# An order of the first attention steps: the second query in a bank of its own, the last batch's inverse behind it

**Profile.** The page is one execution under the profiler, slowest core; times in us unless marked ns, Lnnn a source line. Parts: engine busy times, 40 slices in busy tenths (PEclk is TensorE's granted clock), DMA queues, the critical chain, the costliest instruction groups (busy, mean ns, idle before and its releaser), DMA issues.

```text
span 616.2 us, 10966 instructions
## 1 busy us (share of the span) xinstructions
PE 504.7 (82%) x3893; PEld 408.5 (66%) x3893; DVE 499.4 (81%) x978; ACT 362.0 (59%) x769; POOL 242.5 (39%) x208
## 2 busy tenths in 40 slices
PE   2017766799999999999669999999999999357893
PEld 1002323478788878888448999999999999223462
DVE  4999986599988888886638979989999899458894
ACT  3344435588887778776217556574565455437772
POOL 3253245644444445540653185442333510360012
PEclk9999888899999999999979999999999999788897
DMA  8300004000230000000269798899769751130001
GB/s 257 150 1 0 1 0 136 2 2 2 77 104 2 2 1 10 27 1 2 70 244 361 273 330 197 275 280 322 272 244 337 283 108 69 51 104 0 8 25 38
DMA packets 36531, 71.87 MB, mean 117 GB/s; under 512 B 5276, under 2 KB 21916, under 8 KB 36220
## 3 DMA queue, kind: packets, MB, share of 16 engines
q10 hardware_dynamic: 15280, 40.77, 20.0%
q1 hardware_dynamic: 18123, 22.26, 10.7%
q0 software_dynamic: 3072, 8.14, 5.2%
HBM read 66.03 MB, written 5.12 MB: 115 GB/s over the span
## 4 chain that ended last, share of the span: by engine, by line
PE 49%; DVE 30%; issue 7%; ACT 6%; DMA 3%; another core or an unknown queue 2%; SPq 1%; ACTq 1%; POOL 0%; DVEq 0%; POOLq 0%
PE pb L454 10%; PE pw L454 8%; PE sc L520 6%; PE pt L706 5%; PE po L454 5%; PE pb L706 4%; PE sc L706 4%; PE pt L531 3%; DVE areg L1341 2%; DVE areg L1723 2%; DVE areg L1325 2%; DVE areg L1323 2%; DVE areg L1312 1%; DVE rs L1779 1%
## 5 line engine op out<-in xcount | busy, mean ns | idle before, releaser
L1929 POOL TENSOR_TENSOR breg<-breg,con 128x512 f32<-128x512 f32 x36 | 46.9, 1302 | 89.6 <-ACT breg L956 89.6
L454 PE MATMUL pb<-areg,wreg 128*128 128x512 f16 x240 | 63.5, 406 | 14.3 <-ACT breg L956 13.0
L964 ACT ACTIVATE breg<-breg,mx 128x128 f32<-128x128 f32 (+1 forms) x128 | 56.7, 447 | 3.2 <-DVE mx L1467 3.2
L454 PE MATMUL pw<-areg 128*128 128x256 f16 x406 | 56.5, 273 | 1.4 <-DVE areg L1730 1.4
L1115 ACT CAST areg<-areg 128x512 f16<-128x512 f32 (+1 forms) x46 | 25.9, 565 | 49.3 <-DVE areg L1716 46.8
L706 PE MATMUL pb<-areg,wreg 128*128 128x128 f32 x448 | 52.7, 275 | 0.6 <-issue 0.6
L706 PEld LDWEIGHTS pb<-areg,wreg 128*128 128x128 f32 x448 | 51.3, 192 | 0.9 <-issue 0.8
L454 PEld LDWEIGHTS pb<-areg,wreg 128*128 128x128 f16 x240 | 22.9, 102 | 42.7 <-ACT breg L956 14.2
L706 PE MATMUL pt<-areg,wreg 128*128 128x128 f32 x424 | 49.9, 275 | 1.3 <-DMA wreg<-in_L_ffn_w 1.3
L706 PEld LDWEIGHTS pt<-areg,wreg 128*128 128x128 f32 x424 | 48.5, 192 | 1.6 <-DMA wreg<-in_L_ffn_w 1.5
L706 PE MATMUL sc<-areg,wreg 128*128 128x128 f32 x416 | 49.0, 275 | 0.0
(11 more groups left out here) (261 smaller groups left out, 1262.9 us busy)
## 6 DMA issues: line engine op xcount, KB each, us to landing
wreg<-in_L_ffn_w ACTq DMA_DIRECT2D x40, 896.0 KB
wreg<-in_L_ffn_w SPq DMA_DIRECT2D x14, 896.0 KB
ys_dram<-areg ACTq DMA_DIRECT2D x23, 128.0 KB
wreg<-in_L_ffn_wq SPq DMA_DIRECT2D x1, 2048.0 KB, 8.9
wreg<-in_L_ffn_wo SPq DMA_DIRECT2D x1, 2048.0 KB, 8.1
areg<-in_fside_BxSxS ACTq DMA_DIRECT2D x4, 256.0 KB, 5.7
x_in<-in_x SPq DMA_DIRECT2D x4, 256.0 KB, 4.3
h_dram<-areg SPq DMA_DIRECT2D x8, 128.0 KB
```

What stands on the lines that cost most here:

```text
L454: last = nc.tensor.matmul(bank, w(a), m(b), start=first and k == 0, stop=final and k == 2)
L964: last = nc.scalar.activation(pr[:, parity, b, o:o + w], pr[:, parity, b, o:o + w], ACT.Exp, bias=mx[:, parity, k:k + 1], scale=-1.0, accu ...
L1929: G.tensor_tensor(t2[:, parity, :].rearrange("p (b n) -> p b n", b=2), t2[:, parity, :].rearrange("p (b n) -> p b n", b=2), rope_sin.rearr ...
```

**Starting point.**

- three runs, us: 618.45, 618.65, 615.74 (median 618.45)
- profiled execution, us: 618.01, span 616.2
- share of the span busy: PE 82%, PEld 66%, DVE 81%, ACT 59%, POOL 39%
- 82.3 to 101.6 us: PE, DVE, ACT, POOL busy, granted clock: 13.49, 13.62, 8.93, 10.89 us; 0.82
- 101.6 to 126.5 us: 18.77, 14.91, 14.56, 15.73 us; 0.93
- 126.5 to 150 us: 23.48, 22.83, 20.16, 10.94 us; 1.00
- 602 to 616 us: 6.16, 5.40, 3.62, 3.10 us; 0.79

**Reference program.**

```python
def block_0(x):                     # x: (4, 256, 256), the first block
    # 1. two-way recurrence over the 256 positions, keys = values = fside
    a = a * decay + exp(k) * v      # numerator, and the same without v: denominator
    b = b * decay + exp(k)
    # both also in reverse; the ratio, times sigmoid(x) and a factor of cond: r
    # 2. attention
    h = rmsnorm(r, ln_w)
    q = (h @ wq).reshape(B, S, 16, 128)
    k = (h @ wk).reshape(B, S, 4, 128)
    v = (h @ wv).reshape(B, S, 4, 128)
    q, k = apply_rope(q, cos, sin), apply_rope(k, cos, sin)
    scores = where(causal, q @ k.T / sqrt(128), min)
    o = softmax(scores) @ v
    x1 = o @ wo + r
    # 3. 8 experts, the 2 best for each token
    h = rmsnorm(x1, ff_ln_w)
    out = sum_e gate_e * (silu(h @ w1[e]) * (h @ w3[e]) @ w2[e]) + x1
x = x + block_0(x)
# the second block: the recurrence again, then
y = down(fp8(silu(gate(fp8(x))) * up(fp8(x))))   # inner width 704
x = x + y
```

**Patch.** Query 0 stays in `pb[0]` and query 1 goes to `pb[1]`. Its product waits for the swap of the fourth key alone, and its rotation stands ahead of `invert(3)` and `mixing_ratio(3)`, which move from step 0 to step 1 on VectorE. The other side work is spread anew over steps 1 to 5: the low halves of the query weights over steps 2 and 3, the last batch's squares, inverse root and normalised rows in step 3, its hidden transposes in step 4 (into the bank `po`), then key 4 and values 6 and 7 in step 4, and keys 5, 6 and 7 in step 5 (key 6 in the bank `pw`). For keys 6 and 7 VectorE does the multiplication by the sine. At the end of the kernel the four filler products ahead of the last transposes are taken out, and ten instead of two follow the last round of the loop; in the expert stage one weight conversion on ScalarE moves ahead of a wait.

```diff
--- before.py
+++ after.py
...
-            "qkvhi_done qkvlo_done wohi_done wolo_done proj_done rope_done swap_done sin_done radd_done v_done vhi_done vlo_done "
+            "qkvhi_done qkvlo_done wohi_done wolo_done proj_done rope_done swap_done sin_done late_sin_done radd_done v_done vhi_done vlo_done "
             "score_done max_done exp_done recip_done norm_done pT_done pThi_done pTlo_done "
...
         def query_place(u):
-            return KVH + u + (0 if u < KVH else 2 if u == KVH else KVH)
+            return KVH + u + (0 if u <= KVH else 1 if u == KVH + 1 else KVH)
         def key_place(n):
-            return n if n < KVH else 2 * KVH + n - KVH + (n - KVH) // 2
-
-        KEYS_AT = {3: (4, 6, 5), 4: (6, 7, 7)}
+            return n if n < KVH else 2 * KVH + 1 if n == KVH else n + KVH + 2
+
+        def query_bank(u):
+
+            return pb[1] if u == 1 else pb[0]
+
+        def key_bank(n):
+
+            return pb[n % 2] if n < KVH else pw[:, :] if n == 6 else pb[1]
         def route_bank(i):
...
         def ratio_bank(b):
...
             return sc2[:, b % 2, :] if b < 3 else pw[:, :]
+
+        def hidden_bank(b):
+
+            return pt2[:, b % 2, :] if b < 3 else po[:, :]
         def within(u, lag):
...
                     for i in range(TT):
-                        last = nc.tensor.transpose(pt2[:, b % 2, c * S + i * P:c * S + (i + 1) * P],
+                        last = nc.tensor.transpose(hidden_bank(b)[:, c * S + i * P:c * S + (i + 1) * P],
                                                    xn[:, i * D + c * P:i * D + (c + 1) * P], ident)
...
-            def key_bank(n):
-
-                return pb[n % 2] if n < KVH else pb[1]
-
             def keys(n):
-                if n >= KVH:
-                    pe.wait_ge(s["swap_done"], key_place(n - 1) + 1)
+                if n == 6:
+                    pe.wait_ge(s["vlo_done"], NT)
+                elif n >= KVH:
+                    pe.wait_ge(s["swap_done"], {4: query_place(1), 5: key_place(4), 7: key_place(5)}[n] + 1)
                 elif n >= 2:
...
             def step(u, parity):
                 if within(u, 0):
-                    pe.wait_ge(s["swap_done"], query_place(u - 1) + 1 if u >= 1 else key_place(2) + 1)
-                    proj(None, pb[0], (u % H) * HD, u // H)
-                if u in (0, 1):
-                    keep_clock(sc2[:, 1, :], 4)
+                    if u <= 1:
+                        pe.wait_ge(s["swap_done"], key_place(2 + u) + 1)
+                    else:
+                        pe.wait_ge(s["swap_done"], query_place(u - 1 if u >= 3 else 0) + 1)
+                    if u == KVH:
+                        pe.wait_ge(s["qkvlo_done"], 3)
+                    proj(None, query_bank(u), (u % H) * HD, u // H)
+                if u == 0:
+                    keep_clock(sc2[:, 1, :], 6)
                 if u == 1:
...
                     values(4)
-                    pe.wait_ge(s["vlo_done"], KVH)
-                    ratio_transposes(3)
+                if u == KVH:
+                    pe.wait_ge(s["vlo_done"], 5)
+                    hidden_transposes(3)
                 if within(u, 2):
...
                     prob_transposes(u - 4, parity)
+                if u == 2:
+                    pe.wait_ge(s["vlo_done"], KVH)
+                    ratio_transposes(3)
+                if u == 3:
+                    pe.wait_ge(s["x0_ready"], B)
+                    values(5)
+                if u == 4:
+                    pe.wait_ge(s["hlo_done"], B)
+                    pe.wait_ge(s["hi_done"], B)
+                    keys(4)
+                    values(6)
+                    values(7)
                 if u == 5:
-                    pe.wait_ge(s["vlo_done"], NT)
+                    keys(5)
+                    keys(6)
+                if u == 6:
                     pe.wait_ge(s["swap_done"], key_place(KU - 1) + 1)
...
                     project_out(u - 6)
-                if u == 2:
-                    pe.wait_ge(s["x0_ready"], B)
-                    values(5)
-                    hidden_transposes(3)
-                    pe.wait_ge(s["qkvlo_done"], 3)
-                if u == 3:
-                    pe.wait_ge(s["hlo_done"], B)
-                    pe.wait_ge(s["hi_done"], B)
-                if u in KEYS_AT:
-                    first, value, second = KEYS_AT[u]
-                    keys(first)
-                    values(value)
-                    keys(second)
+                if u == 5:
+                    keys(7)
                 if u >= QU + 2:
...
                 down_quantised(i - 3)
-                keep_clock(pt2[:, 1, :], 2)
+                keep_clock(pt2[:, 1, :], 2 if i < NT - 1 else 10)
             inner_transposes(NT - 2)
             down_quantised(NT - 3)
-            pe.wait_ge(s["inner_ready"], NT)
-            keep_clock(pb[0], 4)
             pe.wait_ge(s["qtT_copied"], NT - 1)
...
                 for c in range(C):
-                    last = nc.scalar.activation(hT[:, 0, c, b * S:(b + 1) * S], pt2[:, b % 2, c * S:(c + 1) * S],
+                    last = nc.scalar.activation(hT[:, 0, c, b * S:(b + 1) * S], hidden_bank(b)[:, c * S:(c + 1) * S],
                                                 ACT.Copy, scale=wln[:, c:c + 1])
...
             def swap_key(n):
-                swap_halves(key_place(n), pb[n % 2] if n < KVH else pb[1], key_place(n) % 2)
+                swap_halves(key_place(n), key_bank(n), key_place(n) % 2)
             def v_high(n):
...
             def step(u, parity):
...
                     exponentials(u - 3, 1 - parity)
+                if u == 4:
+                    hidden_high(3)
                 if within(u, 4):
...
                 if within(u, 0):
-                    swap_halves(query_place(u), pb[0], query_place(u) % 2)
+                    swap_halves(query_place(u), query_bank(u), query_place(u) % 2)
+                if u == 5:
+                    swap_key(5)
+                    swap_key(6)
                 if within(u, 5):
...
                     v_high(4)
+                if u == 3:
                     squares(3)
-                if u == 2:
                     v_high(5)
                     normalise_rows(3)
-                    hidden_high(3)
-                if u in KEYS_AT:
-                    first, value, second = KEYS_AT[u]
-                    swap_key(first)
-                    v_high(value)
-                    swap_key(second)
+                if u == 4:
+                    swap_key(4)
+                    v_high(6)
+                    v_high(7)
+                if u == 5:
+                    swap_key(7)
                 if u in OUT_WEIGHTS_AT:
...
                     inner_high(n, parity, 1)
+                if n == MT - 2:
+                    w2_high(MT - 1, 1 - parity)
                 if n >= 1:
...
                     act.dma_start(ys_dram[(n - 1) * P:n * P, :], ysb[:, 1 - parity, :]).then_inc(s_y[1 - parity], 16)
-                if n == MT - 2:
-                    w2_high(MT - 1, 1 - parity)
                 if n >= MT - 1:
...
                 for c in range(C):
-                    last = V.scalar_tensor_tensor(hT[:, 1, c, b * S:(b + 1) * S], pt2[:, b % 2, c * S:(c + 1) * S], wln[:, c:c + 1],
+                    last = V.scalar_tensor_tensor(hT[:, 1, c, b * S:(b + 1) * S], hidden_bank(b)[:, c * S:(c + 1) * S], wln[:, c:c + 1],
                                                   hT[:, 0, c, b * S:(b + 1) * S], ALU.mult, ALU.subtract)
...
             def batches_of(x):
...
-            def times_sin(n):
+            def times_sin(n, done=s["sin_done"]):
...
                 V.tensor_tensor(batches_of(t2[:, n % 2, :]), batches_of(t2[:, n % 2, :]),
-                                rope_sin.rearrange("p (a n) -> p a n", a=1).to_broadcast([P, 2, S]), ALU.mult).then_inc(s["sin_done"], 1)
+                                rope_sin.rearrange("p (a n) -> p a n", a=1).to_broadcast([P, 2, S]), ALU.mult).then_inc(done, 1)
             def v_low(i):
...
+            def turn_key(n):
+
+                rope(key_place(n), key_bank(n), key_place(n) % 2)
+
             def normalise(u, parity):
...
             def step(u, parity):
                 if within(u, 0):
-                    rope(query_place(u), pb[0], query_place(u) % 2)
+                    rope(query_place(u), query_bank(u), query_place(u) % 2)
                 if u == H + LAG:
...
                     residual(0, 1)
-                if u == 3:
-                    hidden_low(3)
                 if within(u, 3):
                     normalise(u - 3, 1 - parity)
+                if u == 4:
+                    hidden_low(3)
                 if within(u, 2):
...
                     pT_low(u - 4, parity)
+                if u == 5:
+                    turn_key(5)
+                    turn_key(6)
                 if within(u, 5):
                     o_low(u - 5)
-                if u == 0:
+                if u == 1:
                     invert(3)
```

(40 more changed lines are left out.)

**Predicted.** VectorE's order was taken to set the pace while the attention pipeline fills, from 82 to 126.5 us. The sum 618.45 - 4.5 - 0.8 gave 613.1 us, taken as 613.4 us, range 610.2 to 618.2 us.

**Outcome.** Run time stayed within half a per cent, down by 0.33%.

| | before | changed |
|---|---|---|
| median, 21 runs each, us | 618.45 | 616.82 |
| ratio of the times | | 0.9967 (95% interval 0.9951 to 0.9983) |
| a second measurement, 22 and 12 runs, us | 616.29 | 614.34 |
| its ratio | | 0.9957 (0.9931 to 0.9984) |

What follows compares the result with a forecast made beforehand.

Steps and rivals of the forecast that it cites:

- 4.5 us of lead: Attention filling: last key near 120 us, seventh query's product near 122 us instead of 126.53, 4.5 us gained.
- just move forward: Steady attention steps behind the seventh query: paced by TensorE, they simply start earlier and keep the 4.5 us.
- the way to 620.5 us: Strongest opposing case: last batch's chain slips past 106 us, last keys follow, TensorE's clock falls; 0.09 chance of slower.
- The earlier row maximum: Attention filling: second query's rotation, product and swap precede the reciprocal; first row maximum at about 89 us, 6 us earlier.
- The late rows: Last batch's rows, normalised behind the fourth query's sum on GpSimd, have transposes at about 102 us instead of 97.94.
- The end: Kernel's end: four filler products of 1.38 us no longer precede the last transposes, worth 0.8 us; ten earlier should hold the clock.

Runs made afterwards that it cites:

- The new end alone: The kernel before with only the change's end-of-kernel filler products and earlier ScalarE weight conversion; 615.92 us, ratio 0.9978 (0.9952 to 1.0005).

**Why the prediction was wrong.**

The forecast was 613.4 us, 5.05 us less; measured were 616.82 us, by the ratio 2.0 us less, and in a second measurement 2.65 us less. The direction was right; the size was not.

**The main cause: the lead was read at the wrong point.** The forecast took 4.5 us of lead at the start of the seventh query's product, with which the steady steps begin, and let everything behind it "just move forward", as work that TensorE alone paces. In the kernel before that holds: TensorE was busy for 23.48 of the 23.5 us behind that point. The product did come about 5.9 us earlier (near 120.6 instead of 126.53 us), more than forecast. But in the changed kernel TensorE has gaps behind it, up to the first output projection some products later in the same step, and there the lead was 2.7 us (128.10 instead of 130.78 us). In between it waited 0.90 us for the last key's swap and 2.08 us for VectorE. A second trace of the changed kernel shows the same two waits:

```profile
122.10 0.68 DVE L1402 TENSOR_TENSOR breg<-pb,con 128x512 f32<-128x512 f32 x1
...
123.41 0.58 ACT L971 COPY breg<-pb 64x512 f32<-64x512 f32 x1
124.01 1.06 ACT L1033 ACTIVATE wreg<-wreg 128x1024 f16<-128x1024 f32 x1
124.02 0.69 DVE L1412 TENSOR_TENSOR breg<-breg,con 128x512 f32<-128x512 f32 x1 [1.24 <-ACT breg L971]
...
125.10 2.04 DVE L1514 SCALAR_TENSOR_TENSOR wreg<-wreg 128x1024 f16<-128x1024 f32 x1 [0.39 <-ACT wreg L1033]
...
127.28 0.38 PE L590 MATMUL pb<-wreg,zeros 128*128 128x512 f16 x1 [2.08 <-DVE wreg L1514]
```

The rows stand in order of time. The last key is swapped until 124 us (L971), only then does ScalarE make the high half of the first output weights (L1033), and VectorE the low half (L1514, 2.04 us), for which L590, the first instruction of the projection, waits. Both conversions stand behind the last key's work, and the forecast gave them no term. The trace of the kernel before already had the warning: there the low half was done at 130.32 us (128.34 and 1.98 us), only 0.46 us before the projection at 130.78 us, so a lead of 4.5 us at the projection needed these conversions to come some 4 us earlier too.

With this pair of conversions moved ahead within the same step, and nothing else changed, the projection started at 125.50 us, and the kernel took 612.34 us, 0.80% less than before (interval 0.52 to 1.07%), which is 4.9 us. The changed kernel takes 0.33% less and, in the second measurement, 0.43% less. The trace of that run shows that the wait, and not VectorE's load, held the projection back.

**Behind the wait more was lost, in some executions.** In five traces, all with the new order and with waits of about 1 us and of 2.08 us ahead of the projection, the granted clock stayed at 1.00 behind them in two. In three it fell to 0.50 for about 3 us, and there the way from the first output projection to that of the second pair of batches took 91.53 to 91.54 us instead of 89.86 to 89.89. The 1.65 us are lost in the first step behind the wait. No such fall came in the two traces with the old order, nor in the one without the 2.08 us wait; why the same idle was followed by it three times and not the other two stays open. The forecast had named a fallen clock as the way to 620.5 us, but for another gap, with the side work slipping past 106 us, which did not happen. In the mean of the five traces the kernel gained 3.1 us up to the projection (50.83 for 53.91 us) and lost 1.0 us behind it, 2.1 us gained in sum, where the forecast had 4.5 us. In the changed kernel's second trace the granted clock went from 1.00 to 0.50, that is from 2.4 to 1.2 GHz, behind the idle. By the Trainium skill, page "TensorE: Matmul & The Clock Gate", section "What's actually happening", the array's clock is gated to one of just these two levels by how busy TensorE has lately been; the trace agrees.

**The earlier row maximum was right, its reason was not.** The forecast said that the first row maximum comes 6 us earlier because the second query's product and rotation come ahead of the reciprocal of the last batch on VectorE. It came 5.9 us earlier (89.30 for 95.18 us). But with the reciprocal back ahead of the second query's rotation the kernel took 614.55 us where the changed one took 614.34 us on the same chip, and the maximum stood 12.00 us behind the first query's product instead of 12.48. So the order of those two brings none of the gain, and the number came out right for another reason. What the traces show is that the third query's product (84.37 instead of 90.33 us) no longer waits for the second's swap: the second query now has a bank of its own, and the third waits for the first's swap alone. A kernel with the new order and one bank was not run, so that the bank alone suffices is argued from the waits.

**The late rows were placed about right.** The hidden transposes of the last batch were forecast at 102 us and came at 103.25. The forecast had them wait for the rows normalised behind GpSimd's sums, and these were indeed made only from 101.46 us on. But the transposes also follow the fifth query's product on TensorE, which the forecast did not count. That product waited 6.03 us, until 100.74 us, for VectorE's low halves of the query weights, of which a pair took 3.08 and 3.13 us (one alone took 0.95 us in the kernel before). It then ran at half clock (1.86 us for its first 4 products).

**The end.** Forecast were 0.8 us for taking four filler products out, with the clock held by ten earlier ones. It was not always held: the last 8 down products took 1.04 us in one trace of the changed kernel and 1.91 us in the other. The last four output blocks took 11.12 us in the mean of six traces with the new end, and 11.21 and 12.51 us in the two with the old. The forecast left out the weight conversion on ScalarE that moved ahead of a wait; the expert stage took 0.53 us less in every trace with it. The new end alone, in the kernel before, measured 0.22% less with an interval that holds zero (0.9952 to 1.0005).

The parts read from the traces add up to about 3.3 us, from 2.1, 0.5 and 0.7, the last of which rests on only two traces with the old end. The two measured differences are 2.0 us (1.1 to 3.0) and 2.65 us (1.0 to 4.3). The runs do not tell what makes up the rest. The stretch from the filler products ahead of the quantised ones to the first output block alone took 44.7 and 45.4 us in the two traces with the old order and 42.4 to 46.2 us in the six with the new one, five of them below 44. The change does not touch it, and the granted clock fell at other points of it from trace to trace. Single traces do not show whether it took less on account of the change.

**What to carry to other kernels.**

When a pipeline's filling is rearranged, read the gain at the instruction behind which the pacing engine is never idle again, and list everything that this instruction waits for: one conversion of 2.04 us at the end of another engine's queue held back more than a third of a lead of 5.9 us. Look for idle time of that engine earlier in the same step and put it there. And a short gap on TensorE can cost more than its length: here it was followed by half clock in three traces of five, for 1.65 us more.

**What the hardware showed that I had not expected.**

VectorE and GpSimd slow each other, and in these rows the one that starts later pays. A conversion of 128x768 numbers from f32 to f16 on VectorE took 0.95 us with GpSimd idle, and a GpSimd addition or multiplication of 128x512 took 1.27 us where VectorE did not hold it up. Timeline of the changed kernel's second trace, with the two conversions of a pair as single rows:

```profile
90.56 1.27 POOL L1963 TENSOR_TENSOR breg<-breg,con 128x512 f32<-128x512 f32 x1 [0.76 <-ACT breg L971]
...
91.51 1.14 DVE L1394 SCALAR_TENSOR_TENSOR wreg<-wreg 128x768 f16<-128x768 f32 x1
91.98 1.80 POOL L1958 TENSOR_TENSOR breg<-breg 128x512 f32<-128x512 f32 x1
92.58 2.02 DVE L1394 SCALAR_TENSOR_TENSOR wreg<-wreg 128x768 f16<-128x768 f32 x1
```

and of the kernel before:

```profile
96.29 0.95 DVE L1374 SCALAR_TENSOR_TENSOR wreg<-wreg 128x768 f16<-128x768 f32 x1
...
96.55 1.82 POOL L1929 TENSOR_TENSOR breg<-breg,con 128x512 f32<-128x512 f32 x1 [1.32 <-ACT breg L956]
```

The addition at 91.98 us began with about 0.6 us of the first conversion left and took 0.53 us longer. The second conversion began at 92.58 us with 1.20 us of that addition left and took 1.07 us longer. In the kernel before, the conversion began 0.26 us ahead of the GpSimd multiplication and kept its 0.95 us, and the multiplication took 1.82 us. The Trainium skill, page "SBUF — State Buffer", section "Who interferes with whom", names one pair of ports that these two engines share, held by one of them at a time; the trace agrees in that each operation that began inside the other grew by nearly what was left of it.

Filler products do not fix the clock either. The same ten, ahead of the same gap, were followed by last down products at full clock in four of the six traces with the new end and at half clock in two.
